# New orders on all five engines for a perceiver layer and a decoder layer: 55 filler matmuls ahead of 24 steps in place of 58 ahead of 26

## Chip, cores and metric

The kernel runs on the 8 cores of one Trainium2 chip, each of which takes one of 8 sequences and exchanges nothing with the others. The metric is the device time of the slowest core in microseconds (us), the median of the runs.

## What is computed

Per sequence: `x` of 512 tokens by 256, and a context of 64 tokens by 256. A perceiver layer (16 heads of 16) is followed by a decoder layer with causal self-attention, cross-attention and feed-forward. All of it is float32. Cut to what matters:

```python
# L0
q, k, v = x @ Wq + bq, inp @ Wk + bk, inp @ Wv + bv
x = x + softmax(q k^T / 4) v @ Wo + bo
x = x + gelu(x @ W1 + b1) @ W2 + b2
# L1
h = ln(x); q, k = rope(h @ sa_wq + bq), rope(h @ sa_wk + bk)
x = x + causal_attn(q, k, h @ sa_wv + bv) @ sa_wo + bo
h = ln(x); q, k = rope(h @ ca_wq + bq), rope(y @ ca_wk + bk)
x = x + attn(q, k, y @ ca_wv + bv) @ ca_wo + bo
h = ln(x); x = x + gelu(h @ fc1_w + b1) @ fc2_w + b2
```

## The kernel before

The 512 tokens are cut into two halves (h = 0, 1) of two tiles of 128 tokens. The work has three layers: l = 0 (perceiver), 1 (self-attention), 2 (cross-attention and second feed-forward). It is cut into named steps, as `("up", l, h, c)`, chunk c of the first feed-forward product. A step is a chain of parts on engines: matmuls on PE, then an evacuation of the PSUM bank by ACT or DVE, sometimes something on POOL.

`Plan` makes the program before anything is issued. `lay_down` names steps, what each needs and which buffers it holds; `order_steps` plays an assumed course of events with assumed durations (`KINDS`, `OTHERS`) and lets every engine that comes free take the offered step of the highest urgency. The urgency of a step is the length of what follows it, plus a favour for half 0, plus its own number in the table `NUDGE`. The table `MOVED` says which steps run on another engine than their kind does. The result is one fixed order for each of PE, ACT, DVE, POOL and SP, and the assignment of 8 PSUM banks and some SBUF buffers. On the chip nothing is chosen any more: an engine takes its steps in that order, and waits on semaphores for the inputs and for the earlier reader of the buffer.

Where the played course leaves PE idle ahead of a step for longer than `FILL_SPARE` (150), with `FILL_TIME` (225) each, `self.fill` gives that step fillers: matmuls of `ident` by `ident` into the bank that the step is about to take, whose result is overwritten. A filler waits for the earlier reader of that bank (line 884 on):

```python
if step in plan.fill:
    pool, n_fill = plan.fill[step]
    for read in readers_before(pool, step):
        pe.wait_ge(*read)
    for _ in range(n_fill):
        mm(banks[unit(pool, step)][:, 0:P], ident[:], ident[:], True, True)
```

The places of which the prediction speaks, with their lines in the kernel before:

- The opening. PE first runs three matmuls of `ones` (line 847, helper `mm`, as all matmuls but the transposes). SP issues the loads one after the other (line 620): `stream<-in_x` is `("fetch", h)`, half h of x; `wq_whole` is the first query weight; `ctx_ck` a key weight of the context. x is transposed by `("turn", "x", ...)` (L940), then come the queries (`turned, wq`).
- The weights of the second feed-forward go into the tiles of the first (`up_w`, `down_w`): the four pieces `w11` may be loaded after the last `up` of layer 0, the four pieces `w21` after the last `down`. A piece is split (`wsplit`): ACT writes the high part (L1150), then DVE (L1311) or POOL (L1564) the low part.
- The self-attention. Its keys and queries go through `heads`, rotation (`sine` L1251, `rope` L1409, `ropeadd`), and transposes `qflip`, `kflip` (L1009), evacuated to `qstack` (ACT L1189) and `kstack` (ACT L1196). Then for each half and each group g of four heads: `peak` (scores for the maximum, four banks), `max` (DVE L1459, and a short read of the accumulator), `shift` (L1044, then DVE L1468), `score` (PE, four banks), `exp` or `dexp` (ACT L1213; the latter also POOL L1644), `weigh` (PE), `weighed` (ACT L1229 or DVE L1483).
- Layer norms: `stats`, `aggr` on DVE, `rstd` on POOL, `norm` on DVE, `pass` (transpose, L951), `high` (ACT L1179), `level` (DVE L1340 or ACT L1179), `low` (DVE L1346 or POOL L1570); the halves `turned_hi` and `turned_lo` are what `heads` and `up` multiply.

Of the kernel before, what the change touches and what calls it, by code (L numbers as in the profile page):

```python
# [126 lines left out]
    ("base", 0, 0): "dve", ("base", 2, 0): "dve", ("cflip", 0): "act", ("cflip", 2): "act", ("ckeys", 0): "act",  # L127
    ("ckeys", 2): "act", ("clear_vals", 2): "dve", ("cweighed", 2, 0, 0): "dve", ("cweighed", 2, 1, 0): "dve",
    ("fbase", 0, 1): "dve", ("fbase", 2, 1): "dve", ("hid", 0, 0, 0): "dve", ("hid", 0, 0, 4): "dve",
    ("hid", 0, 0, 5): "dve", ("hid", 0, 0, 6): "dve", ("hid", 0, 0, 7): "dve", ("hid", 0, 1, 1): "dve",  # L130
    ("hid", 0, 1, 3): "dve", ("hid", 0, 1, 5): "dve", ("hid", 0, 1, 6): "dve", ("hid", 2, 0, 0): "dve",
    ("hid", 2, 0, 2): "dve", ("hid", 2, 0, 3): "dve", ("hid", 2, 0, 4): "dve", ("hid", 2, 0, 6): "dve",
    ("hid", 2, 1, 0): "dve", ("hid", 2, 1, 2): "dve", ("hid", 2, 1, 3): "dve", ("hid", 2, 1, 6): "dve",
    ("level", "f", 2, 1, 0): "act", ("level", "x", 1, 0, 1): "act", ("level", "x", 1, 1, 0): "act",
    ("level", "x", 1, 1, 1): "act", ("level", "x", 2, 0, 1): "act", ("low", "x", 1, 1, 0): "pool",
    ("low", "x", 1, 1, 1): "pool", ("low", "x", 2, 1, 1): "pool", ("qflip", 1, 0, 1): "dve",
# [8 lines left out]
    ("wsplit", "w11", 2): "dve", ("wsplit", "w11", 3): "dve", ("wsplit", "w20", 1): "dve",
    ("wsplit", "w20", 2): "dve", ("wsplit", "wk1", 0): "dve", ("wsplit", "wo0", 0): "dve",
    ("wsplit", "wo1", 0): "dve", ("wsplit", "wq0", 0): "dve",
# [1580 lines left out]
```

How the kernel before makes its waits and increments, by code:

```python
    def wait_ge(self, semaphore, value):  # L614
        if self.reached.get(semaphore.name, 0) < value:
            self.engine.wait_ge(semaphore, value)
            self.reached[semaphore.name] = value
# [177 lines left out]
        @block.sync  # L795
# [16 lines left out]
                        "behind": lambda: (mask[:, 512 - P:], d["behind"]),  # L812
                        "rope_cos": lambda: (rope_cos[:].rearrange("p a b -> p (a b)"), d["rope_cos"]),
                        "rope_sin": lambda: (rope_sin[:].rearrange("p a b c -> p (a b c)"), d["rope_sin"]),
                    }.get(name, lambda: (ctx_w[name][:].rearrange("p k n -> p (k n)"), d[name][0]))()
                    if name == "small":
                        sp.wait_ge(*end_of("dve", ("clear_small",)))
                    sp.dma_start(into, src).then_inc(const_loaded[name], 16)
                elif kind == "fetch":
# [3 lines left out]
                      .then_inc(x_loaded[h], 16)  # L823
                elif kind == "wload":
                    _, w, j = step
                    if w == "w11":
                        for end in latest(*[end_of("pe", ("up", 0, h, c)) for h in range(HALVES) for c in range(FC)]):
                            sp.wait_ge(*end)
                    elif w == "w21":
                        for end in latest(*[end_of("pe", ("down", 0, h, c)) for h in range(HALVES) for c in range(FC)]):
                            sp.wait_ge(*end)
                    sp.dma_start(piece_of(W[w][2], w, j), d[w][j]).then_inc(piece_loaded[w, j], 16)
                elif kind == "store":
```

## Time and profile before

| what | us |
|---|---|
| median of 3 runs | 193.23 |
| lowest and highest of the runs | 192.75, 194.01 |
| profiled execution, whole | 193.82 |
| its span on the slowest core (core 6) | 192.1 |
| spans of the other cores | 189.3 to 192.0 |

The profiled execution takes 1.7 us more than the span of its slowest core: launch and end lie around the span. Times inside the trace count from the span's start. Core 1 (189.7) kept the full TensorE clock; core 6, the slowest, did not, and both are read.

### The profile page before, as it was taken

The page shows a single profiled execution, that of the slowest core. Times are in us where ns is not written, and L with a number is a line of the kernel's source. Part 1 is how long each engine was busy: PE and PEld are TensorE (multiplying, and loading weights), DVE is VectorE, ACT ScalarE, POOL GpSimd, SP SyncE. Part 2 cuts the span into 40 slices and gives each one's busy share as a digit, 9 for nine tenths or more (in the row PEclk, how much of TensorE's full clock was granted, in tenths as well). Part 3 has the DMA queues.
Part 4 walks back from the last instruction along what each step waited for, and adds up shares of the span by engine and source line. Part 5 has one row for each costly group of instructions (what it writes and reads, how often), then busy time and mean ns, then how long its engine had stood idle before and what let it go on. Part 6 is the DMA issues. An engine that isn't in the chain of part 4 may idle for free.

```text
span 192.1 us, 4942 instructions; the slowest of 8 cores (189.3 to 192.1 us)
## 1 busy us (share of the span) xinstructions
PE 180.3 (94%) x1966; PEld 147.0 (77%) x1966; DVE 131.3 (68%) x391; ACT 96.7 (50%) x206; POOL 68.5 (36%) x105
## 2 busy tenths in 40 slices
PE   6979989999999989999999999998999999999993
PEld 3579766799999977679756544767876887999992
DVE  6276959455457888789778867745995884767621
ACT  2365666784546064534853653594215408727350
POOL 8037618413071037655740213072523240221131
PEclk9999999999999997599999999999999999999999
DMA  3899980000000188000000000000000000000101
GB/s 101 189 302 308 276 296 2 3 0 5 0 0 3 40 182 215 5 2 0 3 3 0 0 3 2 3 0 5 0 3 0 3 0 3 0 5 0 55 0 55
DMA packets 6472, 9.96 MB, mean 52 GB/s; under 512 B 1329, under 2 KB 2737, under 8 KB 6450
## 3 DMA queue, kind: packets, MB, share of 16 engines
q1 hardware_dynamic: 6450, 9.65, 17.8%
q8 instruction: 15, 0.25, 0.6%
q14 instruction: 7, 0.06, 0.1%
HBM read 9.13 MB, written 0.52 MB: 50 GB/s over the span
## 4 chain that ended last, share of the span: by engine, by line
PE 67%; DVE 13%; ACT 7%; DMA 6%; issue 3%; POOL 2%; SPq 1%; DVEq 0%; POOLq 0%
PE bank L847 57%; DVE masked L1459 5%; DMA stream<-in_x 3%; DMA up_w_whole<-in_w 3%; ACT probs L1213 2%; PE bank L940 2%; PE bank L1009 2%; PE bank L1107 2%; ACT turned_hi L1179 2%; DVE tops L1446 1%; PE bank L951 1%; PE bank L1044 1%; ACT cprobs L1203 1%; SPq L620 1%; DVE feed L1331 1%
## 5 line engine op out<-in xcount | busy, mean ns | idle before, releaser
L1459 DVE CUSTOM_DVE_ANT_0 masked<-bank,mask 128x128 f32<-128x128 f32 (+3 forms) x64 | 27.6, 484 | 7.2 <-PE bank L847 7.1
L1213 ACT ACTIVATE probs<-bank 128x384 f32<-128x384 f32 (+1 forms) x48 | 21.3, 541 | 15.8 <-PE bank L847 15.8
L1639 POOL TENSOR_TENSOR hid_lo<-gelu,hid_hi 128x256 fp32r<-128x256 f32 x14 | 10.7, 765 | 45.8 <-DVE hid_hi L1510 37.1
L1237 ACT ACTIVATE gelu<-bank,cols 128x256 f32<-128x256 f32 x32 | 15.0, 476 | 21.2 <-PE bank L847 21.1
L1644 POOL TENSOR_SCALAR_AFFINE_SELECT probs<-probs 128x256 f32<-128x256 f32 x32 | 14.4, 473 | 30.3 <-ACT probs L1213 30.3
L847 PE MATMUL bank<-ident 128*128 128x128 f32 x116 | 20.0, 303 | 0.2 <-DVE tops L1459 0.2
L847 PEld LDWEIGHTS bank<-ident 128*128 128x128 f32 x116 | 16.1, 204 | 5.1 <-DVE tops L1459 1.9
L847 PE MATMUL bank<-turned_hi,up_w_hi 128*128 128x256 f32 x64 | 18.8, 294 | 0.2 <-DVE turned_lo L1346 0.2
L847 PE MATMUL bank<-down_w_hi,hid_hi 128*128 128x256 f32 x64 | 18.6, 290 | 0.0
L847 PE MATMUL bank<-turned_hi,up_w_lo 128*128 128x256 f32 x64 | 18.1, 283 | 0.0
L847 PE MATMUL bank<-turned_lo,up_w_hi 128*128 128x256 f32 x64 | 18.1, 283 | 0.0
L847 PE MATMUL bank<-down_w_hi,hid_lo 128*128 128x256 f32 x64 | 17.8, 278 | 0.0
L847 PE MATMUL bank<-down_w_lo,hid_hi 128*128 128x256 f32 x64 | 17.7, 277 | 0.0
L847 PE MATMUL bank<-kstack,qstack 32*128 32x128 f32 (+3 forms) x128 | 14.0, 521 | 1.9 <-ACT kstack L1196 0.9
L1166 ACT ACTIVATE turned_hi<-bank 128x256 fp32r<-128x256 f32 x20 | 7.4, 388 | 14.6 <-PE bank L940 14.4
L1357 DVE TENSOR_TENSOR turned_lo<-bank,turned_hi 128x256 fp32r<-128x256 f32 x20 | 8.0, 421 | 8.1 <-ACT turned_hi L1166 7.8
L1446 DVE TENSOR_REDUCE tops<-bank 128x4 f32<-128x256 f32 x32 | 11.4, 416 | 2.8 <-PE bank L847 2.8
L847 PEld LDWEIGHTS bank<-turned_hi,up_w_hi 128*128 128x128 f32 x64 | 12.2, 190 | 1.0 <-issue 0.4
L847 PE MATMUL bank<-qstack,kstack 32*128 32x256 f32 (+1 forms) x192 | 12.1, 364 | 0.8 <-DVE tops L1459 0.4
L1179 ACT ACTIVATE turned_hi<-bank,cols 128x256 fp32r<-128x256 f32 x12 | 6.1, 561 | 13.1 <-PE bank L951 13.1
L847 PEld LDWEIGHTS bank<-down_w_hi,hid_hi 128*128 128x128 f32 x64 | 12.1, 188 | 0.2
L847 PEld LDWEIGHTS bank<-turned_lo,up_w_hi 128*128 128x128 f32 x64 | 12.2, 191 | 0.0
(166 smaller groups left out, 469.4 us busy)
## 6 DMA issues: line engine op xcount, KB each, us to landing
down_w_whole<-in_w SPq DMA_DIRECT2D x8, 256.0 KB, 5.9
up_w_whole<-in_w SPq DMA_DIRECT2D x8, 256.0 KB, 6.1
rows_bc<-in_rows SPq DMA_DIRECT2D x1, 896.0 KB, 9.9
ctx_ck<-in_ck SPq DMA_DIRECT2D x2, 256.0 KB, 6.5
stream<-in_x SPq DMA_DIRECT2D x2, 256.0 KB, 5.3
wq_whole<-in_wq SPq DMA_DIRECT2D x2, 256.0 KB, 7.3
wo_whole<-in_wo SPq DMA_DIRECT2D x2, 256.0 KB, 8.1
ctx_cv<-in_cv SPq DMA_DIRECT2D x2, 256.0 KB, 10.9
```

Source lines behind the costliest of these rows:

```text
L847: return nc.tensor.matmul(out, stationary, moving, start=start, stop=stop, **kw)
L940: last = nc.tensor.transpose(out[:, k * P:(k + 1) * P], src[:, k * P:(k + 1) * P], ident[:])
L1009: last = nc.tensor.transpose(out[:, g * P:(g + 1) * P], group(pad_of(("ropeadd", l, h, i))[:, int(kind == "kflip")], g), ident[:])
L1166: last = nc.scalar.activation(turned[h][0][:, :, i * P:(i + 1) * P], src[:, 0:D].rearrange("p (k n) -> p k n", k=KT), ACT.Copy)
L1179: last = nc.scalar.activation(into, bank_of(("pass", which, l, h, k))[:, 0:TH], ACT.Identity, scale=col(f"g{n}", k), bias=col(f"shift{n}", k))
L1213: last = nc.scalar.activation(probs[unit("probs", step)][:, 0:width], banks_of(("score", h, g, b))[j][:, 0:width], ACT.Exp, scale=SCALE)
L1237: last = nc.scalar.activation(into[:], src[:, 0:TH], ACT.Gelu_apprx_tanh, bias=col("b11" if l else "b10", c))
L1357: last = nc.vector.tensor_tensor(turned[h][1][:, :, at], src[:, 0:D].rearrange("p (k n) -> p k n", k=KT), turned[h][0][:, :, at].bitcast(F ...
L1446: last = nc.vector.tensor_reduce(tops_of(l, h, i)[:, 0, row_of(j, 0):row_of(j, GROUPS)], banks_of(("cpeak", l, h, i))[j][:, 0:GROUPS * S]. ...
L1459: last = nc.vector.tensor_tensor_reduce(masked[:, n % 2, 0:n_keys], banks_of(("peak", h, g, i))[j][:, 0:n_keys], mask[:, 512 - n_keys:], 1 ...
L1639: last = nc.gpsimd.tensor_tensor(hid[u][1][:], gelu[u][:], hid[u][0][:].bitcast(F32), ALU.subtract)
L1644: last = nc.gpsimd.affine_select(out=t, in_=t, compare_op=ALU.is_ge, fill=0.0, base=0, pattern=[[0, 2], [1, P]], channel_multiplier=-1)
```

## The change

Two tables of numbers are replaced, `MOVED` and `NUDGE`; no function, no step, no duration and no number of buffers changes. All five orders, the banks and the fillers come out of them anew. PE has the same 225 steps, 55 fillers ahead of 24 steps in place of 58 ahead of 26. ACT has 181 parts in place of 185, DVE 300 in place of 304, POOL 101 in place of 93. Among what POOL takes over from DVE in the first peaks are `sine` and `rope` of tile 1 of half 1; DVE takes over the addition `base` of half 1 from POOL, and splits two pieces of `w11` and `w21` there in place of three. A few lines of the diff:

```diff
 MOVED = {
...
-    ("weighed", 0, 0): "dve", ("weighed", 1, 1): "dve", ("wsplit", "w10", 0): "dve", ("wsplit", "w11", 0): "dve",
+    ("up", 2, 1, 4): "act", ("weighed", 1, 2): "dve", ("wsplit", "co1", 0): "dve", ("wsplit", "w10", 3): "dve",
...
 NUDGE = {
-    ("aggr", 1, 1): 27035, ("clear_vals", 0): 21106, ("clear_vals", 2): 25080, ("clear_wq",): -3079,
+    ("aggr", 1, 1): 29918, ("ckeys", 0): 32652, ("clear_pads",): -19881, ("clear_small",): 1223,
```

The fillers, by the step that they stand ahead of: in the opening (layer 0) 1, 1, 1, 1 before, now 3, 2, 1, 1. From the first `peak` to the first `peak` of half 1: 2, 2, 1, 3, 3, 3, 1 before, now 2, 2, 1, 2, 2, 1. In the self-attention of half 1 up to the first `heads` of layer 2: 1, 2, 3, 1, 3, 2 before, now 1, 2, 3, 4. After it: 1, 7, 2, 2, 1, 2, 8, 1, 3 before, now 1, 7, 1, 2, 2, 1, 2, 8, 1, 3.

First place: the loads on SP at the start of the program. `stream0<-in_x` is half 0, then half 1. Before:

```order
L620 DMA ctx_ck0<-in_ck0 128x512
L620 DMA ident<-in_ident 128x128
L620 DMA cols<-in_cols 128x32
L620 DMA stream0<-in_x 128x2x256
L620 DMA small<-in_small 1x1536
L620 DMA ctx_t<-in_ctx 128x256
L620 DMA wq0_whole<-in_wq0 128x512
L620 DMA ctx_sin<-in_ctx_sin 128x16
L620 DMA stream0<-in_x 128x2x256
```

Now:

```order
L625 DMA stream0<-in_x 128x2x256
L625 DMA ident<-in_ident 128x128
L625 DMA wq0_whole<-in_wq0 128x512
L625 DMA cols<-in_cols 128x32
L625 DMA small<-in_small 1x1536
L625 DMA ctx_cos<-in_ctx_cos 128x8
L625 DMA stream0<-in_x 128x2x256
L625 DMA ctx_t<-in_ctx 128x256
L625 DMA ctx_ck0<-in_ck0 128x512
```

Both halves of x and the query weight moved ahead, the context's key weight from the first place to the ninth. On PE the query of half 0 now stands ahead of the transposes of half 1.

Second place: ACT at the end of layer 0, from the evacuations of `qflip` and `kflip` (`qstack`, `kstack`) on; `up_w` and `down_w` are the pieces of the second feed-forward, the last two rows belong to the layer norm of half 1. Before:

```order
L1196 ACTIVATE kstack<-bank 128x4x128
L1189 ACTIVATE qstack<-bank 128x4x128
L1150 ACTIVATE up_w_hi<-up_w_whole 128x512 x2
L1196 ACTIVATE kstack<-bank 128x4x128
L1150 ACTIVATE up_w_hi<-up_w_whole 128x512 x2
L1150 ACTIVATE down_w_hi<-down_w_whole 128x512 x4
L1179 ACTIVATE turned_hi<-bank,cols 128x256 x2
L1179 ACTIVATE level<-bank,cols 128x256 x2
```

Now:

```order
L1155 ACTIVATE up_w_hi<-up_w_whole 128x512 x2
L1194 ACTIVATE qstack<-bank 128x4x128
L1155 ACTIVATE up_w_hi<-up_w_whole 128x512
L1201 ACTIVATE kstack<-bank 128x4x128
L1155 ACTIVATE up_w_hi<-up_w_whole 128x512
L1155 ACTIVATE down_w_hi<-down_w_whole 128x512 x2
L1184 ACTIVATE turned_hi<-bank,cols 128x256 x2
L1184 ACTIVATE level<-bank,cols 128x256
L1155 ACTIVATE down_w_hi<-down_w_whole 128x512 x2
```

The last `kstack` now stands behind the third piece of `up_w` (behind the second before), and the layer norm's rows behind the second piece of `down_w` (behind the fourth before). The first `kstack` and `qstack` are on DVE now, and one of the two `level`.

Third place: ACT at the end of the self-attention; `probs` are the exponentials, `out_t` is `weighed`, `turned_hi` and `level` belong to the layer norm ahead of layer 2. Before:

```order
L1213 ACTIVATE probs<-bank 128x512 x4
L1213 ACTIVATE probs<-bank 128x384 x4
L1213 ACTIVATE probs<-bank 128x512 x4
L1213 ACTIVATE probs<-bank 128x384 x4
L1213 ACTIVATE probs<-bank 128x512 x4
L1213 ACTIVATE probs<-bank 128x384 x4
L1229 ACTIVATE out_t<-bank 128x256
L1179 ACTIVATE turned_hi<-bank,cols 128x256 x2
```

Now:

```order
L1218 ACTIVATE probs<-bank 128x512 x4
L1218 ACTIVATE probs<-bank 128x384 x4
L1234 ACTIVATE out_t<-bank 128x256
L1218 ACTIVATE probs<-bank 128x512 x4
L1218 ACTIVATE probs<-bank 128x384 x4
L1218 ACTIVATE probs<-bank 128x512 x4
L1218 ACTIVATE probs<-bank 128x384 x4
L1184 ACTIVATE turned_hi<-bank,cols 128x256 x2
```

`weighed` of group 1 came from DVE to ACT, and `weighed` of group 2, which stood ahead of the layer norm, went from ACT to DVE.

## Rows read from the trace of the kernel before

**Rows 1.** Spans and mean granted clock of the cores.

```profile
core 1: 189.7 us, clock 1.000
...
core 6: 192.1 us, clock 0.982
```

**Rows 2.** The page's totals, then its granted clock in 40 slices (tenths).

```profile
PE 180.3 (94%) x1966; PEld 147.0 (77%) x1966; DVE 131.3 (68%) x391; ACT 96.7 (50%) x206; POOL 68.5 (36%) x105
...
PEclk9999999999999997599999999999999999999999
```

**Rows 3.** The page's chain that ended last, share of the span by engine.

```profile
PE 67%; DVE 13%; ACT 7%; DMA 6%; issue 3%; POOL 2%; SPq 1%; DVEq 0%; POOLq 0%
```

**Rows 4.** The page's groups: fillers; busy us, mean ns, idle before.

```profile
L847 PE MATMUL bank<-ident 128*128 128x128 f32 x116 | 20.0, 303 | 0.2 <-DVE tops L1459 0.2
```

**Rows 5.** Core 1 by windows: us, busy PE, PEld, DVE, ACT, POOL, granted clock, DMA.

```profile
38.00:70.00 32.00, 32.00 (x272) 31.64 (x271) 19.65 (x48) 17.09 (x41) 7.74 (x10) 1.00 0.11 22
70.00:94.00 24.00, 21.98 (x243) 17.46 (x242) 22.00 (x91) 13.99 (x29) 16.36 (x22) 1.00 0.25 62
```

**Rows 6.** Core 6 by windows, the same columns.

```profile
70.00:82.00 12.00, 10.38 (x83) 8.01 (x86) 9.92 (x57) 6.55 (x12) 7.45 (x8) 0.72 0.47 121
82.00:94.00 12.00, 11.61 (x137) 9.71 (x133) 11.51 (x32) 5.59 (x13) 6.36 (x10) 1.00 0.01 2
```

**Rows 7.** Core 1, PE at the start: start, us, form, count [idle before <-releaser].

```profile
1.51 5.49 PE L847 MATMUL bank<-ones 128*128 128x512 f32 x6 [1.51 <-DVE ones L1245]
7.42 0.44 PE L940 MATMUL bank<-ident,stream 128*128 128x128 f32 x2 [0.42 <-DMA stream<-in_x]
...
11.39 0.66 PE L940 MATMUL bank<-ident,stream 128*128 128x128 f32 x4 [1.15 <-DMA stream<-in_x]
```

**Rows 8.** Core 1, PE among the first peaks.

```profile
74.57 0.94 PE L847 MATMUL bank<-ident 128*128 128x128 f32 x6
...
79.55 0.71 PE L847 MATMUL bank<-kstack,qstack 32*128 32x256 f32 x8 [1.04 <-ACT level L1179]
```

**Rows 9.** Core 1, ACT between 69 and 79 us.

```profile
71.55 1.30 ACT L1150 ACTIVATE up_w_hi<-up_w_whole 128x512 fp32r<-128x512 f32 x2 [0.97 <-DMA up_w_whole<-in_w]
...
77.94 1.00 ACT L1179 ACTIVATE turned_hi<-bank,cols 128x256 fp32r<-128x256 f32 x2
```

**Rows 10.** Core 6, ACT at the same place.

```profile
70.59 0.63 ACT L1150 ACTIVATE up_w_hi<-up_w_whole 128x512 fp32r<-128x512 f32 x1 [1.09 <-DMA up_w_whole<-in_w]
71.12 0.58 ACT L1196 ACTIVATE kstack<-bank 128x512 f32<-128x512 f32 x1
```

**Rows 11.** Core 1, DVE and POOL among the peaks.

```profile
78.82 0.68 DVE L1311 TENSOR_TENSOR up_w_lo<-up_w_whole,up_w_hi 128x512 fp32r<-128x512 f32 x1
...
80.91 1.27 POOL L1564 TENSOR_TENSOR down_w_lo<-down_w_whole,down_w_hi 128x512 fp32r<-128x512 f32 x1
...
81.69 1.04 DVE L1311 TENSOR_TENSOR up_w_lo<-up_w_whole,up_w_hi 128x512 fp32r<-128x512 f32 x1
...
85.57 0.90 DVE L1251 TENSOR_TENSOR sine<-raw,rope_sin 128x512 f32<-128x512 f32 x1
```

**Rows 12.** Core 1, all engines, 103 to 104 us.

```profile
103.45 1.14 PE L847 MATMUL bank<-kstack,qstack 32*128 32x512 f32 x8 [0.16 <-ACT probs L1213]
103.67 0.68 ACT L1166 ACTIVATE turned_hi<-bank 128x256 fp32r<-128x256 f32 x2
```

**Rows 13.** Core 1, PE and its filler at 118 us.

```profile
118.00 0.49 PE L847 MATMUL bank<-ident 128*128 128x128 f32 x2
118.70 1.15 PE L847 MATMUL bank<-qstack,kstack 32*128 32x256 f32 x16 [0.21 <-DVE out_t L1483]
```

**Rows 14.** Core 1, all engines, the end of the self-attention.

```profile
127.20 0.47 ACT L1229 ACTIVATE out_t<-bank 128x256 f32<-128x256 f32 x1
127.66 1.02 ACT L1179 ACTIVATE turned_hi<-bank,cols 128x256 fp32r<-128x256 f32 x2
...
129.85 0.39 PE L847 MATMUL bank<-cq_hi,turned_hi 128*128 128x256 f32 x1 [0.43 <-DVE turned_lo L1346]
```

More of the change, by code:

```diff
@@ L126 @@
 MOVED = {
[L127 to L136, printed above, removed]
@@ L145 @@
[L145 to L147 removed]
+    ("base", 0, 0): "dve", ("base", 0, 1): "dve", ("base", 1, 1): "dve", ("base", 2, 0): "dve", ("cflip", 2): "act",
+    ("ckeys", 2): "act", ("clear_vals", 2): "dve", ("cweighed", 0, 0, 1): "dve", ("cweighed", 0, 1, 0): "dve",
+    ("cweighed", 0, 1, 1): "dve", ("cweighed", 2, 0, 1): "dve", ("cweighed", 2, 1, 0): "dve",
@@ new lines @@
+    ("level", "f", 2, 0, 1): "act", ("level", "f", 2, 1, 1): "act", ("level", "x", 1, 0, 0): "act",
+    ("level", "x", 1, 0, 1): "act", ("level", "x", 1, 1, 0): "act", ("level", "x", 2, 0, 1): "act",
+    ("low", "f", 2, 0, 1): "pool", ("low", "f", 2, 1, 0): "pool", ("low", "x", 1, 0, 0): "pool",
+    ("low", "x", 1, 1, 0): "pool", ("low", "x", 1, 1, 1): "pool", ("low", "x", 2, 1, 1): "pool",
+    ("qflip", 1, 0, 0): "dve", ("qflip", 1, 1, 0): "dve", ("qflip", 2, 0, 0): "dve", ("query", 1, 0): "dve",
@@ new lines @@
+    ("rope", 1, 1, 1): "pool", ("rope", 2, 0, 0): "pool", ("rope", 2, 0, 1): "pool", ("rope", 2, 1, 1): "pool",
+    ("ropeadd", 1, 0, 1): "pool", ("ropeadd", 2, 1, 0): "pool", ("ropeadd", 2, 1, 1): "pool",
+    ("sine", 1, 0, 0): "dve", ("sine", 1, 0, 1): "dve", ("sine", 1, 1, 0): "dve", ("sine", 2, 1, 0): "dve",
[4 rows of a table added]
+    ("up", 2, 1, 4): "act", ("weighed", 1, 2): "dve", ("wsplit", "co1", 0): "dve", ("wsplit", "w10", 3): "dve",
+    ("wsplit", "w11", 1): "dve", ("wsplit", "w20", 1): "dve", ("wsplit", "w20", 2): "dve",
@@ new lines @@
+    ("down", 2, 0, 6): -132784, ("fetch", 0): 32350, ("fetch", 1): 41677, ("heads", 1, 0, 1): -222098,
+    ("heads", 1, 1, 0): -327613, ("heads", 2, 0, 1): -22411, ("heads", 2, 1, 1): -8134,
+    ("high", "x", 2, 0, 1): -80268, ("kflip", 1, 0, 0): -232202, ("kflip", 1, 0, 1): -249656,
+    ("kflip", 1, 1, 1): 21473, ("max", 0, 0, 0, 2): 24258, ("max", 0, 0, 0, 3): 23102, ("max", 0, 1, 1, 0): 61590,
+    ("max", 0, 1, 1, 1): -132764, ("max", 0, 1, 1, 2): 16607, ("max", 0, 1, 1, 3): 19201, ("max", 0, 2, 0, 0): 15240,
@@ new lines @@
+    ("max", 0, 2, 0, 1): 25956, ("max", 0, 2, 0, 3): 36492, ("max", 0, 3, 1, 1): -251490, ("norm", 1, 1, 0): 66422,
+    ("norm", 1, 1, 1): 55718, ("norm", 2, 1, 0): 30137, ("pass", "x", 1, 1, 1): -16699,
+    ("pass", "x", 2, 0, 1): 104468, ("peak", 0, 0, 1): -67859, ("peak", 0, 1, 0): -53074, ("peak", 0, 3, 0): 95770,
+    ("peak", 0, 3, 1): -189545, ("peak", 1, 2, 0): -106426, ("peak", 1, 3, 0): -100879, ("peak", 1, 3, 1): 14582,
+    ("qflip", 1, 0, 0): -223581, ("qflip", 1, 1, 0): 14598, ("qflip", 2, 0, 1): 52907, ("query", 0, 1): 47706,
```

45 lines of the change are left out of this document (20 added, 25 removed), and 29 rows, old and new, of tables (MOVED, NUDGE).

## Prediction, made before the changed kernel ran

> **What bounds the kernel now.** I read the cores first. The launch ends with its slowest core, and two of them matter: core 1, at the full clock throughout, spans 189.7 us, and core 6, slowest of the eight, 192.1 us at a mean clock of 0.982 [rows 1]. The reader is to see that 2.4 us lie between cores that run the same orders, so a table of orders can win or lose on them differently. The page's totals come next: PE is busy for 180.3 of 192.1 us, DVE for 131.3, and the row of the granted clock has one dip, near 40% of the span [rows 2]. The chain that ended last gives PE 67% and DVE 13% [rows 3]. But busy is not the same as needed: 20.0 us of PE's time are the 58 fillers, two records each, 116 in all [rows 4]. A filler covers a wait, so the waits that an order can win are hidden inside PE's 94%.
>
> Windows tell where. From 38 to 70 us PE is busy for 32.00 of 32.00 with no waits: there an order wins nothing, since all 225 steps stay. From 70 to 94 us PE is busy for 21.98 of 24.00, fillers among it, and DVE for 22.00: the first peaks are DVE's stretch, fed by ACT and POOL (16.36) [rows 5]. The opening waits for loads, and the end of the self-attention for ACT and DVE. The work is thus bound by PE, with windows in which DVE or a load ends last.
>
> What a filler costs: three in a row (six records) take 0.94 us [rows 8], one (two records) takes 0.49 [rows 13]. So one more costs (0.94 - 0.49) / 2 = 0.22, and the first about 0.27 beyond that. A filler whose wait is gone only delays PE; one that stands in a wait costs nothing.
>
> **The opening.** PE cannot start sooner than its `ones` matmuls end, 1.51 + 5.49 = 7.00. Its first transpose comes at 7.42 after 0.42 of waiting for x, half 1 at 11.39 after 1.15 [rows 7]. With x as the first and seventh load in place of the fourth and ninth, both waits should go: -1.57. Against it stand three fillers more (4 to 7), 3 x 0.22 = +0.7. What is late next are the context's key weight and its angles, moved behind: `ckeys` now stands behind the queries, with eight loads ahead of its own. No row shows that wait. I bound it at 0 and at 1.15, the longest of the two that it replaces, and take 0.2. Sum -0.7, between -1.5 and +0.5.
>
> **The first peaks (70 to 94).** Fillers go from 15 to 10: 5 x 0.22 = -1.1, if the waits they stood in are gone. DVE is what they waited for, and it loses one `sine` (0.90) and one `rope` of the same shape, taken at 0.68 to 0.90, and one split of 0.68, and gains an addition of the same shape, 0.68 at the low end [rows 11], and a `level`, which ACT had. That one no row of this stretch prices on DVE; half of what ACT takes for two high parts (1.00, rows 9) makes 0.5. Together -0.90 - 0.68 - 0.68 + 0.68 + 0.5 = -1.1 of its 22.00. On ACT, the layer norm of half 1 began at 77.94 behind four pieces of `down_w`, and PE waited 1.04 for its `level` at 79.55 [rows 8, 9]. Now two of the four go behind it. At 0.65 each (1.30 for two pieces, rows 9) that is -1.3 for the norm, and most of the 1.04 can go. Against these gains stand three things. The last `kstack` is behind a third piece of `up_w`: on core 6 the second piece arrived late and ACT waited 1.09 for it, `kstack` following at 71.12 [rows 10], and a third costs 0.65 more, unless its load starts earlier. Second, DVE and POOL, both fuller, now end closer together. Third, each filler stands behind the reader of its bank, so one that is badly placed is late with what it precedes; one such, ahead of a peak that takes the bank of `level`, looks uncovered by about 1 us. I book -1.1 - 1.0 + 0.4 + 1.0 = -0.7, with -2.0 (both gains whole) and +1.0 (the three against, the gains half) as bounds.
>
> **The self-attention.** Group 0 of half 1: two evacuations of ACT, 0.68 for both, stood ahead of the fourth exponential, and PE waited 0.16 for `probs` behind two fillers [rows 12]. One of the two now stands behind four more exponentials: half of 0.68 is -0.3. Group 1: PE waited 0.21 for DVE's copy of `out_t` behind one filler of 0.49 [rows 13]; ACT does this copy now, and the filler is gone: -0.2 - 0.3 (of 0.49, what a step behind does not refill) = -0.5. Four fillers now stand in one place instead of one and three, so their number is the same there. Group 2: the copy on ACT began at 127.20 and held up the layer norm's evacuation until 127.66, 0.46, and PE waited another 0.43 for the product of that norm at 129.85 [rows 14]. The copy is DVE's now, and two fillers ahead of `heads` go: -0.4. Sum -1.2. Zero is the upper bound, if DVE, which takes the copy, becomes what the norm waits for; -1.8 the lower.
>
> **Layer 2.** Two or three parts change engine, and one filler is added: +0.22, half of it covered, +0.1, between -0.5 and +0.7. The loads of weights beside these stretches are hidden under 38 to 70 us.
>
> **Sum.** -0.7 - 0.7 - 1.2 + 0.1 = -2.5. The profiled execution took 193.82 us whole (its span 192.1 and 1.7 around it): 191.3. It lies 0.6 above the median 193.23, from which the same sum gives 190.7. I predict between the two, near the median: 190.9. About 1%, 1.9 us, is what a measurement of this kernel can tell from no change: 191.3 and 195.2 are the bounds. Only 0.4 us lie between the forecast and the first.
>
> **Rival 1: the waits move and do not go; the time stays.** Fillers are ordered by assumed durations, and a wait that the trace does not show can be where they were. For it speaks that DVE's two splits of one shape took 0.68 and 1.04 us, the second while POOL was at work on its own of 1.27 [rows 11]: DVE pays up to 0.36 for a neighbour, and POOL has two more large parts. By the row, four such meetings cost 4 x 0.36 = 1.4 in the first peaks. With the opening at 0 and the self-attention at half, -0.6, the total is 0 + 0.7 - 0.6 + 0.1 = +0.2, some 193.4; I give 192.6 as the middle of this case, since the 1.1 less on DVE is in the order for certain. Against it speaks just that: whoever is late, it is less by DVE's own work.
>
> The Trainium skill, "SBUF — State Buffer", section "Who interferes with whom", says that a DVE instruction with two inputs in SBUF contends with a GpSimd instruction that reads SBUF, and that the later one waits for the whole of the other. By that rule the `sine` and `rope` moved to POOL could each hold a DVE part back for all of a POOL part, where the row shows 0.36 of a possible 1.27. The row is nearer to a partial lock, or to a late meeting. The measured 0.36 goes into the sum above, and the rule's whole wait would put the first peaks at about +2.5 and the total near 194.
>
> **Rival 2: the clock falls and stays down; slower.** On core 6 the granted clock was 0.72 from 70 to 82 us, so half level for 2 x 0.28 x 12 = 6.7 us [rows 6]. It came where PE had been waiting on the first peaks. The 2.4 us between cores 1 and 6, less 0.9 for the late load (1.09 on ACT), make 1.5 for 6.7 us: cheap, because PE was waiting anyhow. Directly behind, from 82 to 94, PE is busy for 11.61 of 12.00 [rows 6], where a us at half level costs 0.5. Five fillers fewer is less work in just that place. If the half level lasts for 12 us of that packed stretch, it costs 12 x 0.5 x 0.97 = 5.8: 190.9 + 5.8 = 196.7. It decides from 195.2, that is 4.3 / 0.5 = 9 us. Against it: the fillers go because real work takes their place, and in the row of the page's clock the dip recovered by itself. On seven other cores it would not matter, but the slowest sets the time.
>
> The Trainium skill, "TensorE: Matmul & The Clock Gate", section "What's actually happening", says that a throttled clock is the default and that activity releases it. The trace agrees: core 1, its waits filled, kept 1.00 through the first peaks [rows 5]. Whether fewer fillers are enough for that, no row shows.
>
> **Rival 3: more than the sum.** If both gains of the peaks are whole and the loads come on time, the bounds -1.5, -2.0, -1.8 give 187.9 with layer 2 at 0; half of the way, 189. That the change does not do what it says is no case: the orders show it.
>
> **Chances.** The forecast (189.8 to 191.9) 0.42, rival 1 (191.9 to 194.5) 0.38, rival 2 0.08, rival 3 0.12. The range goes from 189.0 to 194.3: it leaves out rival 2 (0.08), the lower part of rival 3 and a little of rival 1, and holds the unknown costs. Faster than 191.3: two thirds of the forecast's case, 0.28, most of rival 3's, 0.12, and a part of rival 1's on good loads, 0.09: together 0.49. Within 1%: 0.42. Slower: 0.09.
>
> **What would show it.** Right: x's first transpose at 7.0 with no wait and half 1's before 11; PE's wait for `level` under 0.3; layer norm of half 1 on ACT at about 76.5; in the row of groups 110 records of fillers at some 19 us; core 1's span 187.2. Wrong: a new wait of over 0.5 for the context's keys or `kstack`; splits and additions on DVE at 1 us and more; core 6 or another below 0.97 in its mean clock; `heads` of layer 2 waiting for DVE's `out_t`. If core 1 gains 2.5 and the slowest core nothing, the steps were right and the loads or the clock took it back.

## The result, and the profile after

The changed kernel takes 195.86 us, median of 4 runs (195.47 to 195.91), against 193.62 for the kernel before in the same job (192.75 to 194.32): ratio 1.0123, 95% interval 1.0071 to 1.0175. It is slower by 1.2%. The forecast was 190.9 in a range of 189.0 to 194.3. In some executions, whatever the kernel, cores of a die or single ones run some per cent longer at a lower clock; these slow executions count in no ratio and no time below.

The first view is again that of the cores:

```profile
core 0: 193.7 us, clock 0.982
core 1: 189.9 us, clock 1.000
...
core 6: 193.7 us, clock 0.982
```

Core 1, at the full clock, spans 189.9 where it spanned 189.7 [rows 1]. Cores 0 and 6 span 193.7. So the loss of the launch is on cores whose clock fell, and the gain forecast for the undisturbed ones isn't there either. Two questions follow from it.

The page's totals and its clock, and its row of the fillers:

```profile
PE 179.3 (93%) x1960; PEld 146.3 (76%) x1960; DVE 135.9 (70%) x384; ACT 95.8 (49%) x205; POOL 75.4 (39%) x113
...
PEclk9999999999999999579999999999999999999999
...
PE 64%; DVE 24%; issue 4%; ACT 4%; POOL 3%; DVEq 0%; POOLq 0%
...
L852 PE MATMUL bank<-ident 128*128 128x128 f32 x110 | 18.4, 298 | 0.7 <-DVE tops L1451 0.5
```

The dip in the clock is as deep as before and lies a slice later [rows 2], DVE's share of the chain went from 13% to 24% [rows 3], and the fillers from 20.0 to 18.4 us [rows 4]. The windows of core 1, as in [rows 5], show PE full from 38 to 70 as before and DVE down from 22.00 to 20.91 among the peaks, about the 1.1 us that the prediction counted; POOL is up from 16.36 to 17.85:

```profile
38.00:70.00 32.00, 32.00 (x285) 31.50 (x269) 21.36 (x50) 16.36 (x38) 9.43 (x12) 1.00 0.13 34
70.00:94.00 24.00, 21.71 (x242) 16.84 (x240) 20.91 (x89) 13.87 (x29) 17.85 (x23) 1.00 0.17 46
```

**Where the time went, by stretch.** From the starts of the same PE steps in the two traces, in us. The first `up` is given on the cores without a fall in the opening, the peaks apart by what the norm did. Measured is the mean difference of the same cores.

| stretch | before | after | forecast | measured |
|---|---|---|---|---|
| start to the first `up` | 36.6 to 37.6 | 37.9 to 38.5 | -0.7 | +1.0 |
| first `up` to the first `peak` | 33.4 | 33.6 | 0 | +0.2 |
| first `peak` to first `peak` of half 1 | 23.2 to 25.1 | 21.9 to 22.2 on four cores, 23.1 and 24.3 on cores 3 and 4, 26.0 and 26.2 on cores 6 and 0 | -0.7 | -1.8 on the four, +1.4 and +2.1 on cores 6 and 0 |
| from there to the first `heads` of layer 2 | 35.6 | 34.9 | -1.2 | -0.7 |
| from there to the first `up` of layer 2 | 29.3 | 29.6 | +0.1 with the next row | +0.3 |
| from there to PE's end | 27.5 | 28.4 | see above | +0.9 |

**Why cores 0 and 6 lose four us.** Core 1 first, DVE, POOL and PE among the peaks (`feed` is the `norm` of half 1, `down_w_lo` the low part of a w21 piece on POOL):

```profile
74.37 0.73 DVE L1336 TENSOR_SCALAR feed<-stream,moments,inv_std 128x256 f32<-128x256 f32 x2
75.22 2.50 POOL L1569 TENSOR_TENSOR down_w_lo<-down_w_whole,down_w_hi 128x512 fp32r<-128x512 f32 x2 [0.93 <-ACT down_w_hi L1155]
75.45 0.63 PE L956 MATMUL bank<-ident,feed 128*128 128x128 f32 x4
```

And core 0:

```profile
73.85 2.54 POOL L1569 TENSOR_TENSOR down_w_lo<-down_w_whole,down_w_hi 128x512 fp32r<-128x512 f32 x2
73.95 2.59 DVE L1336 TENSOR_SCALAR feed<-stream,moments,inv_std 128x256 f32<-128x256 f32 x2
76.89 0.63 PE L956 MATMUL bank<-ident,feed 128*128 128x128 f32 x4 [2.00 <-DVE tops L1464]
```

The same two DVE instructions took 0.73 and 2.59 us. On core 0 w21's piece had landed sooner, so POOL began its split 0.10 us ahead of them, and they lasted as long as POOL's two. (The row of PE names `tops`: besides `feed`, which ended at 76.54, `pass` needs its bank, which was read by a `max` that DVE runs right behind the two `norm` and that ended at 76.75. What holds the `norm` holds both.) PE waited 2.00 us, and behind this wait the clock fell. Core 0 by windows, with the columns of [rows 5]:

```profile
72.00:78.00 6.00, 3.63 (x41) 2.48 (x34) 6.00 (x32) 1.92 (x4) 3.97 (x5) 0.99 0.55 159
78.00:85.00 7.00, 6.63 (x44) 5.27 (x44) 6.02 (x31) 3.13 (x5) 3.08 (x3) 0.52 0.02 5
```

PE was busy for 3.63 of 6.00 us, and then, with work enough (6.63 of 7.00), at 0.52 of its clock. The stretch of the peaks took 26.16 on core 0 and 22.02 on core 1: 4.1 more, of which 1.9 are the wait (2.00 less core 1's 0.14) and about 2.3 the clock. The pairing holds on all eight cores of this execution: both `norm` slow on 0, 4 and 6, each with a long fall in the peaks; one slow on 3, with a fall of half the length; none slow on 1, 2, 5 and 7, and no fall in their peaks. (Core 2's clock fell as well, but between 18 and 24 us, in the opening.)

Before, the two `norm` did not stand together; one was slow on cores 0 and 5, and both, each by itself, on 3 and 7. Core 3 of before:

```profile
73.87 1.51 DVE L1331 TENSOR_SCALAR feed<-stream,moments,inv_std 128x256 f32<-128x256 f32 x1
73.97 3.94 POOL L1564 TENSOR_TENSOR down_w_lo<-down_w_whole,down_w_hi 128x512 fp32r<-128x512 f32 x3 [0.26 <-ACT down_w_hi L1150]
76.58 1.48 DVE L1331 TENSOR_SCALAR feed<-stream,moments,inv_std 128x256 f32<-128x256 f32 x1
```

This core's span, 192.0, was among the two slowest, and nothing in my rows of before looked at it. In the kernel before, though, held `norm` and falls do not pair: core 6, the slowest, had its at 0.41 and 0.63, and its clock fell at about 74 us, ahead of them; cores 0, 5 and 7 had held ones and no fall.

The Trainium skill, "SBUF — State Buffer", section "Who interferes with whom", says that DVE in a mode that uses two ports contends with GpSimd, that the first to issue has the shared pair for its whole instruction, and that the other is blocked in the meantime. By that rule a `norm` behind a POOL part of 1.27 takes up to 1.27 longer; 2.59 for two, with 0.73 alone, agrees, and so does the order of the starts.

### The profile page after: what moved, and what is told of

It is laid out like the page before. It is cut to its first block, busy times and chain, and to the rows that moved or that the text cites. A ratio compares the mean times of both kernels' runs of the same rounds, so it can differ in the third digit from the quotient of the medians.

```text
span 193.7 us, 4934 instructions; the slowest of 8 cores (189.9 to 193.7 us)
## 1 busy us (share of the span) xinstructions
PE 179.3 (93%) x1960; PEld 146.3 (76%) x1960; DVE 135.9 (70%) x384; ACT 95.8 (49%) x205; POOL 75.4 (39%) x113
## 3 DMA queue, kind: packets, MB, share of 16 engines
q1 hardware_dynamic: 6450, 9.65, 17.5%
## 4 chain that ended last, share of the span: by engine, by line
PE 64%; DVE 24%; issue 4%; ACT 4%; POOL 3%; DVEq 0%; POOLq 0%
PE bank L852 55%; DVE masked L1464 5%; DVE tops L1451 4%; PE bank L1014 3%; DVE feed L1336 2%; DVE qstack L1473 2%; PE bank L945 2%; PE bank L956 2%; ACT probs L1218 1%; PE bank L1112 1%; POOL stream L1638 1%; DVE stream L1508 1%; ACT turned_hi L1184 1%; DVE stream L1394 1%; PE bank L1049 1%
## 5 line engine op out<-in xcount | busy, mean ns | idle before, releaser
L1464 DVE CUSTOM_DVE_ANT_0 masked<-bank,mask 128x128 f32<-128x128 f32 (+3 forms) x64 | 27.6, 485 | 4.7 <-PE bank L852 4.4
L1242 ACT ACTIVATE gelu<-bank,cols 128x256 f32<-128x256 f32 x32 | 15.3, 477 | 18.4 <-PE bank L852 18.2
L1649 POOL TENSOR_SCALAR_AFFINE_SELECT probs<-probs 128x256 f32<-128x256 f32 x32 | 13.2, 436 | 27.7 <-ACT probs L1218 27.7
L1644 POOL TENSOR_TENSOR hid_lo<-gelu,hid_hi 128x256 fp32r<-128x256 f32 x15 | 11.4, 770 | 24.7 <-DVE hid_hi L1515 20.9
L852 PE MATMUL bank<-ident 128*128 128x128 f32 x110 | 18.4, 298 | 0.7 <-DVE tops L1451 0.5
L852 PE MATMUL bank<-down_w_hi,hid_hi 128*128 128x256 f32 x64 | 18.4, 288 | 0.0
L852 PEld LDWEIGHTS bank<-ident 128*128 128x128 f32 x110 | 15.1, 201 | 4.3 <-issue 2.1
L852 PEld LDWEIGHTS bank<-turned_hi,up_w_lo 128*128 128x128 f32 x64 | 12.2, 190 | 0.0
```

The costliest lines, as they stand in the source:

```text
L852: return nc.tensor.matmul(out, stationary, moving, start=start, stop=stop, **kw)
L1242: last = nc.scalar.activation(into[:], src[:, 0:TH], ACT.Gelu_apprx_tanh, bias=col("b11" if l else "b10", c))
L1464: last = nc.vector.tensor_tensor_reduce(masked[:, n % 2, 0:n_keys], banks_of(("peak", h, g, i))[j][:, 0:n_keys], mask[:, 512 - n_keys:], 1 ...
L1644: last = nc.gpsimd.tensor_tensor(hid[u][1][:], gelu[u][:], hid[u][0][:].bitcast(F32), ALU.subtract)
L1649: last = nc.gpsimd.affine_select(out=t, in_=t, compare_op=ALU.is_ge, fill=0.0, base=0, pattern=[[0, 2], [1, P]], channel_multiplier=-1)
```

## The experiments

Two theories. **Port**: DVE's instructions held by POOL's make PE wait and the clock fall. **Filler**: the clock falls since five fillers fewer stand among the peaks. In the table, "full" is the mean span of the cores whose mean clock was 0.995 or more, "fell" how many cores were below it, and "full, before" the same mean of the kernel before in the same job. The full-clock mean has a smaller scatter than the launch, which is the worst of eight cores. But the kernel before alone gives 189.61 to 190.07 from job to job, so kernels of different jobs are compared by their distance from before.

| kernel | ratio to before, interval | full, us | full, before | fell |
|---|---|---|---|---|
| before_again | 1.0025, 0.9982 to 1.0067 | 189.66 | 189.73 | 13 of 64 |
| after | 1.0123, 1.0071 to 1.0175 | 190.01 | not recorded | 14 of 32 |
| port_late | 1.0013, 0.9969 to 1.0058 | 189.64 | 189.73 | 13 of 72 |
| decoy | 1.0251, 1.0192 to 1.0310 | (192.1, one core) | 189.73 | 31 of 32 |
| cover | 1.0273, 1.0213 to 1.0333 | 192.41 | 189.73 | 15 of 32 |
| before_port | 0.9916, 0.9885 to 0.9948 | 188.49 | 189.68 | 11 of 80 |
| open_before | 0.9873, 0.9801 to 0.9945 | 188.24 | 189.68 | 2 of 24 |
| ffn_before | 0.9955, 0.9921 to 0.9990 | 188.85 | 189.68 | 27 of 80 |
| best | 0.9839, 0.9791 to 0.9888 | 187.29 | 189.68 | 6 of 40 |
| fbase_dve | 0.9994, 0.9957 to 1.0032 | 189.66 | 189.61 | 15 of 80 |
| var_early | 0.9911, 0.9867 to 0.9956 | 189.09 | 190.07 | 5 of 72 |
| x_first | 0.9871, 0.9822 to 0.9919 | 188.50 | 189.61 | 1 of 32 |
| nofill | 0.9935, 0.9900 to 0.9970 | none | 189.61 | 80 of 80 |
| open_port | 0.9969, 0.9918 to 1.0020 | 190.18 | 190.07 | 3 of 56 |

**port_late: the suspect taken out.** The edit, ahead of the numbering of the steps, moves POOL's three low parts of w21 from the first peaks to about 95 us:

```diff
+        pool, late = self.program["pool"], [("wsplit", "w21", j) for j in range(3)]
+        pool[:] = [s for s in pool if s not in late]
+        at = pool.index(("dexp", 0, 3, 0, 3)) + 1
+        pool[at:at] = late
```

> The changed kernel, but POOL's low parts of the w21 pieces 0 to 2 stand behind its last exponential part of half 0 (about 95 us, where POOL was idle for 11 us), not among the first peaks. Port theory: on cores 0, 4 and 6 of the changed kernel DVE's two `norm` of half 1 took 2.6 us instead of 0.73, because POOL's split had begun 0.04 to 0.11 us ahead of them; PE waited 1.2 to 2.1 us for them and the clock fell for 6.8 us. So here both `norm` take 0.73 on every core, no core waits over 0.3 ahead of `pass` of half 1, no clock falls in the first peaks, the peaks take about 22.0 us on all cores, and the launch is at 191.7 to 192.3. Filler theory (five fillers fewer let the clock fall, whatever DVE does): clocks fall as often as in the changed kernel, the launch stays at 195 to 196.

Core 0, the same rows:

```profile
73.82 0.73 DVE L1340 TENSOR_SCALAR feed<-stream,moments,inv_std 128x256 f32<-128x256 f32 x2
74.91 0.63 PE L960 MATMUL bank<-ident,feed 128*128 128x128 f32 x4
```

The pair took 0.73 on all eight cores, the peaks 21.9 on all eight, and no clock fell in them. That is the port theory, and with it the loss of the launch is gone: a ratio of 1.0013 in place of 1.0123. But the launch, 193.30, was 1.0 us above the upper end of what I expected: in this execution cores 3 and 4 fell in the opening, between 18 and 36 us, and spanned 191.7 and 193.0. The changed order has a second weak place, and why the clock falls there stays open.

**decoy: the suspect put back alone.** Port_late, and in POOL's code ahead of the `low` of half 1 (a wait for the load of `rows_bc` stands ahead of it):

```diff
+                    for n in range(2 if step == ("low", "x", 1, 1, 0) else 0):
+                        nc.gpsimd.tensor_tensor(probs[10 + n][:], rows_bc[:, 0:2, :].rearrange("p a d -> p (a d)"),
+                                                rows_bc[:, 2:4, :].rearrange("p a d -> p (a d)"), ALU.subtract)
```

> port_late with the suspect put back alone: right behind `rstd` of half 1 POOL runs two subtractions of 128x512 with two inputs in SBUF, which need no load and write into buffers of exponentials that are not in use yet (their results are overwritten). Port theory: both `norm` take about 2.6 us on all eight cores, PE waits about 2 us on all of them and the clock falls on most of them; the launch is at 195 to 196, and the fastest core at 192 or more (189.9 in the changed kernel). If it is the late or early load of w21 and not POOL's work: `norm` stays at 0.73 and the launch at that of port_late.

Core 1, which was quick in the changed kernel:

```profile
74.35 2.54 POOL L1579 TENSOR_TENSOR probs<-rows_bc 128x512 f32<-128x512 f32 x2
...
74.46 2.58 DVE L1340 TENSOR_SCALAR feed<-stream,moments,inv_std 128x256 f32<-128x256 f32 x2
```

2.57 or 2.58 on all eight cores, a fall in the peaks on all eight, the launch at 197.32, above my 195 to 196. No load of w21 is in the decoy, so it is POOL's work and not the time of the load that slows the norm.

**cover: nine fillers ahead of the wait.** The changed kernel with nine fillers ahead of `pass` of half 1:

```diff
+        self.fill[("pass", "x", 1, 1, 0)] = ("bank", 9)
```

> The changed kernel with nine fillers (about 2.0 us) ahead of the first `pass` of half 1, where PE waited up to 2.06 us. It parts what the wait costs by itself from what the clock costs. If the wait makes the clock fall: no fall in the first peaks, cores with a slow `norm` lose nothing against now by the fillers and gain the fall back, some 2 us, so that these cores span 191.5 to 192; cores with a quick `norm` lose 2.0 and span about 191.9 as well; the launch at 193.3 to 194. If falls come from the place as a whole and not from this wait: falls as before, the launch at 196 to 198.

This went wrong, and tells less than I hoped: the wait was not filled. A filler waits for the earlier reader of its bank, and for `pass` that is the `max` which DVE runs behind the two `norm`. So the fillers stood behind the wait and not in it. Core 5, where both `norm` were slow:

```profile
76.73 3.90 PE L853 MATMUL bank<-ident 128*128 128x128 f32 x18 [2.00 <-DVE tops L1465]
```

On cores with a quick norm the peaks took 23.9, the 2.0 more that nine fillers cost. With one `norm` slow PE waited 0.9 to 1.0, the peaks took 24.7 to 24.8, and the clock stayed up in them on cores 0, 3 and 6. Core 7, with one slow, fell at 80.0. Where both were slow (core 5) it fell as well, at about 76.9, right behind the wait and with nine fillers to run, and the peaks took 27.4. Cores 0, 1 and 7 also fell in the opening, which this edit does not touch. The launch at 198.42 is thus no measure of the wait's price, and the split of 4.1 into 1.9 and 2.3 above rests on the trace alone. Untested is also whether the five fillers that the change took away would have kept the clock through a wait of 2.0 us.

**before_again** gives the reference for the table.

> The kernel before, unchanged, for the spans and clocks of each core in more executions. By the port theory its `norm` of half 1, which stand apart from each other, are slow one at a time (1.2 to 1.5 us) on the cores whose load of w21 comes early; the slowest core spans 191.5 to 192.5 in each execution, the fastest 189.3, and falls of the clock cost 1.5 to 2.5 us where the changed kernel's cost 2.5 to 4.

The norms were slow one at a time or both on six of eight cores (1.2 to 1.5 us), the slowest core spanned 190.6 to 193.2 in its runs, the mean of those that fell was 191.4 against 192.8 in the changed kernel. In the traced execution PE's longest wait ahead of `pass` was 1.03 us, and no clock fell in the peaks, on none of the eight cores; core 5, the one with a fall, had it between 12 and 18 us.

**before_port: the port in the kernel before.** The edit of port_late, with four pieces.

> The kernel before with one thing changed: POOL's low parts of w21 behind its last exponential part of half 0. Port theory: before too, one or both `norm` of half 1 took 1.2 to 1.5 us on most cores in place of 0.41; here both take 0.41 to 0.5 on all, falls in the first peaks go, but DVE's other work and the wait for `level` behind four pieces on ACT stay: full-clock cores 0.2 to 0.6 below 189.7, the launch 0.5 to 1.0 below before. Rival: the norm was never the last in before: no difference.

Both `norm` took 0.41 on all cores, and the gain is larger than I expected: 1.2 on full-clock cores, 0.84% on the launch. The stretch of the peaks went from 23.2 to 25.1 us to 21.8 to 22.9. The kernel before paid for the port too.

**open_before, ffn_before, best: the changed kernel's stretches exchanged for those of before.** In these, and in the ones that follow except open_port, the order is given as lists of step numbers, and each engine takes the next one of its list:

```diff
+            if e != "dma":
+                s = steps[GIVEN[e][len(self.program[e])]] if len(self.program[e]) < len(GIVEN[e]) else None
+                for x, part in todo[e]:
+                    if x == s and (part or all(y in started for y in self.follows[s]) and not open_units(s)[1]):
+                        return s, part
+                return None
```

> port_late with the opening of the kernel before: up to the first `up` of layer 0 every engine has the order, the engine of each step and the fillers of before, from there on those of port_late. Opening theory: the new opening costs 0.8 to 1.1 us although x comes 0.8 us sooner, since PE now waits for DVE's `cmax` (0.38 or more, 0.55, 0.55 us) between 18 and 31 us, and it is there that port_late's clock still falls. So: first `up` at 36.6 to 37.6 against 37.5 to 38.9 on cores at the full clock, those cores 188.8 in place of 189.6, hardly a fall between 18 and 36 us, the launch at 191.0 to 192.0. Rival: the second stretch had been tuned to the new opening, and what the opening gives back is lost by the first peak: full-clock cores at 189.4 to 189.8, the launch as port_late.

The first `up` came at 36.2 to 37.6, full-clock cores at 188.24: 1.40 below port_late. The new opening costs 1.4 us. 2 of 24 cores fell where it was 13 of 72, which is too few to say how many of the falls go with it.

> port_late with the end of the kernel before: from the first `up` of layer 2 on every engine has the order and the engines of before. From that step to the last sum the changed kernel took 28.4 us on all eight cores, before 27.5, and 0.62 us of it is a new wait of PE ahead of `pass` of half 1. Expected if the end is a term of its own: 27.5 again on all cores, full-clock cores at 188.7, the launch 0.9 below port_late's. If what stands ahead (layer 2's attention in its new order) makes the end late: 28.0 to 28.4, the launch as port_late.

27.4 to 27.5 on all cores, as before; full-clock cores 0.79 below port_late. The end is a term of its own. The launch, 193.12, still has the falls of the opening.

> port_late with both: opening and end of the kernel before, between them the changed kernel's first peaks and self-attention, w21's low parts late. If the terms add up: full-clock cores at 189.6 - 0.85 - 0.9 = 187.9, of before's 189.7; the launch at 190.0 to 191.0, a ratio of 0.983 to 0.99 to before. If the stretches depend on each other: full-clock cores at 188.5 or more.

187.29 on full-clock cores, where I expected 187.9; port_late less the two terms as measured, 1.40 and 0.79, is 187.45: the terms add up. The launch is at 190.92, 1.6% faster than before, the lowest ratio of this study.

**x_first: is x what the opening waits for?** Before_port with `fetch 0`, `ident`, `fetch 1` as the first loads.

```diff
-SP: ck0, ident, cols, fetch 0, small, ctx, wq0, ctx_sin, fetch 1, ...
+SP: fetch 0, ident, fetch 1, ck0, cols, small, ctx, wq0, ctx_sin, ...
```

> before_port with only the loads moved: half 0 of x first, ident second, half 1 of x third, the rest in before's order; all engines' orders are before's. It tests the first step of the prediction, that the waits of 0.42 and 1.15 us for x are PE's to win. If so: the first `up` at 35.4 to 36.0 on cores that reached it at 36.3 to 37.1, full-clock cores at 187.3 in place of 188.5. If the DMA engines are full (their share was 0.98 from 7 to 18 us) and something else is then late by as much (the context's key weight, the query weight): the waits stand at other loads, the first `up` within 0.4 of 36.7, full-clock cores 188.2 to 188.9.

Core 5, PE at the start, to be read against [rows 7]:

```profile
5.96 0.38 PE L1006 MATMUL bank<-ident,stream 128*128 128x128 f32 x2
7.24 1.13 PE L913 MATMUL bank<-small,ones 128*128 128x256 f32 x4 [0.90 <-DMA small<-in_small]
9.21 0.70 PE L913 MATMUL bank<-small,ones 128*128 128x256 f32 x2 [0.83 <-DMA ctx_t<-in_ctx]
```

The waits for x are gone, and waits of 0.90 and 0.83 for the next loads are there. Core 5 has the longest: over the eight cores PE waited 0.65 us for loads on average, against 1.25 in before_port, but on four cores 0.55 to 0.73 for DVE, which in before_port one core did. The first `up` is at 36.3 to 37.5, full-clock cores at 188.50, before_port's to 0.01. The DMA engines have nothing to spare in this stretch; core 1 of before, by windows (the share is the last column but one):

```profile
7.00:18.00 11.00, 9.43 (x92) 8.52 (x92) 5.92 (x12) 6.93 (x15) 4.43 (x4) 1.00 0.98 289
```

So here the order of the loads moved the waits about and halved those for loads, and nothing of it reached the first `up`. That the full DMA engines are the reason is an inference.

**open_port: the port in the opening.** Port_late with

```diff
+        dve.remove(("wsplit", "w10", 3))
+        dve.insert(dve.index(("cmax", 0, 0, 1, 3)) + 1, ("wsplit", "w10", 3))
...
+                    if w == "wk1":
+                        pool.wait_ge(*last_end(("cadd", 2)))
```

The reason for it, core 1 of the changed kernel, where `pads` is `cadd`:

```profile
27.12 1.27 POOL L1569 TENSOR_TENSOR wk_lo<-wk_whole,wk_hi 128x512 fp32r<-128x512 f32 x1 [2.14 <-ACT wk_hi L1155]
27.26 1.41 DVE L1299 TENSOR_TENSOR pads<-key_raw,key_sin 64x256 f32<-64x256 f32 x1
...
30.05 0.33 PE L1049 MATMUL bank<-ident,tops 128*128 128x128 f32 x1 [0.55 <-DVE tops L1451]
```

and of before:

```profile
35.70 0.41 DVE L1294 TENSOR_TENSOR pads<-key_raw,key_sin 64x256 f32<-64x256 f32 x1
```

> port_late with the same suspect taken out of the opening. `cadd` of layer 2 on DVE took 1.41 us on all eight cores of the changed kernel and port_late and 0.41 on all of before, with POOL's split of the second key weight (1.27) begun 0.15 us ahead of it; DVE's split of w10's piece 3 took 0.68 to 1.74. Here POOL's split waits for `cadd`, and DVE's split stands behind the first `cmax`. Port theory: `cadd` at 0.41, the wait of 0.55 ahead of the last `shift` (about 30 us) gone, the one ahead of `cvals` at 18.6 near zero, the first `up` at 37.2 to 37.6 in place of 37.5 to 38.9, full-clock cores at 188.7 to 189.0 and half as many cores with a fall in the opening. If the order of PE in the opening costs it, whatever DVE does: first `up` within 0.3 of port_late's, full-clock cores at 189.5.

`Cadd` took 0.42 on all cores and the wait of 0.55 was gone: the port is in the opening too. The rest failed. DVE's split, still 0.68 to 1.47 in its new place, stood ahead of a wait of PE of 0.39 to 1.20 ahead of `cscore`, and another of 0.85 came ahead of `rows`; the first `up` stayed at 38.1 to 38.8. Full-clock cores are 0.11 above before's in the same job where port_late's are 0.09 below: 0.2 slower, if anything. So the port is not what the new opening costs as a whole. What the windows show is DVE, of before and after, core 1:

```profile
7.00:38.00 31.00, 29.02 (x391) 23.42 (x392) 21.64 (x52) 20.64 (x44) 15.12 (x12) 1.00 0.66 203
```

```profile
7.00:38.00 31.00, 28.62 (x384) 23.37 (x390) 24.01 (x54) 20.03 (x43) 14.00 (x11) 1.00 0.65 196
```

DVE is busy for 2.4 us more ahead of the first `up`, 1.0 of it the held `cadd`. The 1.4 us can be counted on PE: on port_late's cores without a fall it waited 2.3 us on average before the first `up`, nearly all for DVE, against 1.4 in open_before, and three fillers more are 0.7. Which of DVE's parts makes the waits stays open.

**fbase_dve and var_early: the end.** Fbase_dve gives the addition `fbase` back to DVE; var_early also moves one `hid` part of POOL behind `var` and `rstd`:

```diff
-POOL: ..., hid 2 0 6, fbase 2 1, hid 2 0 5, var 3 1, rstd 3 1, hid 2 0 4, ...
+POOL: ..., hid 2 0 6, var 3 1, rstd 3 1, hid 2 0 5, hid 2 0 4, ...
+DVE: ..., stats 3 1 1, fbase 2 1, aggr 3 1, ...
```

> port_late with one part on another engine: `fbase` of layer 2, half 1 (the addition of 1.30 us on POOL at 168.3 in the changed kernel) is DVE's again, ahead of `aggr`, as before. If it is this part that made the end longer (it stood ahead of the layer norm's `var` and `rstd` on POOL, so that PE waited 0.62 us for `pass`): the end takes 27.6 to 27.8 us in place of 28.4, the wait ahead of `pass` is under 0.1, full-clock cores at 189.0. If the order of the products of that stretch did it: 28.2 or more.

28.25 in place of 28.4: the addition was 0.15 of it. Port_late's DVE, core 1, shows for what it waited:

```profile
168.39 0.25 DVE L1332 BATCH_NORM_AGGREGATE moments<-stats 128x2 f32<-128x6 f32 x2
170.98 1.15 DVE L1340 TENSOR_SCALAR feed<-stream,moments,inv_std 128x256 f32<-128x256 f32 x2 [2.34 <-POOL inv_std L1590]
```

> fbase_dve with one step of POOL moved: the part of `hid` chunk 5 (layer 2, half 0) that stood ahead of `var` and `rstd` of half 1, and waited for ACT until 169.4, stands behind them. If POOL's order is what made the end late: `rstd` ends 0.6 sooner, the wait of 0.49 ahead of `pass` is gone, the end takes 27.8 in place of 28.25 on all cores, full-clock cores at 189.2. The `norm` itself stays at about 1.2 in place of 0.73, since POOL still works beside it. If the wait comes from DVE's own work: 28.2.

The wait ahead of `pass` is gone and the end takes 27.6 on all eight cores, as expected; before took 27.5. (Full-clock cores are 0.98 below before's in the same job, more than this 0.6 explains.) So it was POOL's order: a POOL part that waited for ACT stood ahead of the two short ones for which the layer norm waited.

**nofill: are fillers of use?** Best without the nine fillers ahead of the peaks of half 0.

> best without any filler ahead of the peaks of half 0 (nine fewer, 43 in all), to see whether fillers are what keeps the clock there. Filler theory: many cores fall in the first peaks, each for 2 to 4 us, the launch at 193 or more. Port theory: with the `norm` free no single wait there is over 0.7 us, so falls stay rare, and the launch is within 0.6 of best (191.2), full-clock cores at 187.0 to 187.5.

My expectation failed. Every core fell in every run, 80 of 80, and in the traced execution all eight in the first peaks. Core 3 by windows:

```profile
71.00:82.00 11.00, 8.69 (x76) 5.88 (x71) 10.55 (x62) 4.95 (x8) 2.72 (x5) 0.69 0.39 96
82.00:94.00 12.00, 11.23 (x134) 9.16 (x130) 9.77 (x23) 6.67 (x17) 7.58 (x13) 1.00 0.00 1
```

and the same core of best:

```profile
71.00:82.00 11.00, 9.65 (x94) 7.11 (x91) 11.00 (x65) 5.17 (x8) 3.12 (x6) 1.00 0.32 92
```

All `norm` were as quick as in best, 0.73 for the two. PE was busy for 8.69 of 11.00 in place of 9.65, on this core no wait was longer than 1.1 us, and the clock went to 0.69. The peaks took 22.3 to 24.2 in place of 21.9, the launch 192.49 in place of 190.92 (ratios 0.9935 and 0.9839). So a filler theory holds, though not the one that I set against the port: the ten fillers of the changed order are enough on most cores when no norm is held up (6 of 40 fell), and the one that nofill leaves is too few. A wait of 2 us is one way to a fall, and not the only one. The Trainium skill, "TensorE: Matmul & The Clock Gate", section "What's actually happening", says that activity releases the throttle; the trace agrees here.

## Why the prediction was wrong

**The first peaks (-0.7, measured -1.8 or up to +2.1).** This is the step that failed for the launch, and it stands in rival 1: "The row is nearer to a partial lock, or to a late meeting". It priced a meeting of DVE and POOL at 0.36 from one split that took 1.04, counted the `sine` and `rope` that moved, and never asked which DVE instruction has PE waiting behind it; the term of the peaks has nothing for it. The `norm` does: held by two parts of POOL the pair took 2.59 in place of 0.73, PE waited 2.00, and with the fall of the clock the stretch took 4.1 us more on core 0 than on core 1. In before, cores 0, 3, 5 and 7 had a `norm` at 1.2 to 1.5 in place of 0.41, and I had read cores 1 and 6. The two gains that were booked are about right in size: with POOL's splits out of the way in both kernels the stretch takes 22.4 on average (before_port) and 21.9 (port_late), -0.6. What is more than that on the four quick cores is the hold that the kernel before had paid for. The rule's total of 194 is on the slow side, but by luck: it charged `sine` and `rope`, which port_late leaves on POOL, and there the peaks take 21.9.

**The opening (-0.7, measured +1.0 at the first `up`).** "Both waits should go" came true: in the changed kernel PE waits for no load there, on core 1 as on the other six cores without a fall in the opening. The step that failed is the one after it, "What is late next", which bounded the new wait by 1.15, took 0.2 and looked among loads only. The new waits are for DVE: on core 1 six of them, 0.17 to 0.55, 2.16 together, where the waits ahead of the first `up` had been 1.92 in all, 1.57 for x and 0.35 for ACT. So the waits alone give +0.2 in place of -1.4, and the three fillers +0.7. X_first shows a part of the same in the kernel before: with x first, nothing was gained by the first `up`. The upper bound of +0.5 was too low.

**Rival 2, the clock.** Its mechanism came: the clock fell, stayed down over packed work, and took the launch to the slow side. It priced a us at the half level of packed work at 0.5; on core 0 some 6.8 us cost about 2.3, 0.34 each. Its cause was half right. In this kernel the fall followed the wait of 2.0 us, and port_late, with the same fillers and no such wait, has no fall in the peaks; that fillers hold the clock there at all, nofill shows. It had a chance of 0.08, and the norm that would trigger it was no part of it.

**The self-attention (-1.2, measured -0.7).** Two of its three parts came in size: group 0 gave -0.4 (forecast -0.3). Group 2 gave -0.4 (forecast -0.4): two fillers of 0.71 went, and the wait behind them grew from 0.43 to 0.69. Group 1 did not, -0.1 for a forecast of -0.5. Core 1 of the changed kernel, against [rows 13]:

```profile
117.89 1.15 PE L852 MATMUL bank<-qstack,kstack 32*128 32x256 f32 x16 [0.29 <-DVE tops L1464]
118.96 1.16 PE L852 MATMUL bank<-ident 128*128 128x128 f32 x8
```

The wait of 0.21 became one of 0.29. The filler of 0.49 went, but it stands with the next three now, four in place of three, which gives 0.22 back. The prediction says itself that the number of fillers is the same there, and books one of them as a gain. Some 0.2 more were lost between the groups.

**Layer 2 (+0.1, measured +1.2).** It was given one sentence, "Two or three parts change engine". 0.9 of it lies behind the first `up`. POOL's queue was not walked through: three more parts of `hid` and an addition went to it, and one that waits stood ahead of `var` and `rstd`. The 0.3 ahead of the first `up`, where one filler was added, was not looked into.

**The chip and its slowest core.** The sum was made for core 1 and subtracted from the slowest. The launch is set by whichever of eight cores falls. Full-clock cores are at 190.01, within what the kernel before shows from job to job (189.61 to 190.07); the launch lost 2.2 us. Its cores fell more often (14 of 32, against 13 of 64) and those that fell spanned more (192.8 against 191.4).
